# A three-part transformer block on one core: work of its first and last microseconds put on other engines, and filler matmuls

**Profile.** One profiled execution on the slowest core, in us unless ns is written; L12 is line 12 of the kernel. 1 busy time (PEld: TensorE's weight loads), 2 busy tenths in 40 slices (PEclk: granted clock), 3 DMA queues, 4 the chain that ended last, 5 costly groups with the idle time before them and its releaser, 6 DMA issues.

```text
span 833.3 us, 25750 instructions
## 1 busy us (share of the span) xinstructions
PE 774.8 (93%) x9848; PEld 563.7 (68%) x9848; DVE 689.7 (83%) x1722; ACT 645.6 (77%) x1401; POOL 644.8 (77%) x751
## 2 busy tenths in 40 slices
PE   2668999999999999999999999999999999999954
PEld 1244776677667776687677777687677777687842
DVE  6889968988889788897889888897978888899832
ACT  3676868787997879887997879877897879965634
POOL 2533878788888889879888789879889789877741
PEclk9779999999999999999999999999999999999986
DMA  7134344645263643546162443637163542847220
GB/s 201 20 64 91 92 104 75 132 93 127 27 155 65 118 91 66 129 88 146 28 154 64 105 91 64 143 79 153 29 140 67 117 91 53 154 95 126 40 52 13
DMA packets 98578, 77.95 MB, mean 94 GB/s; under 512 B 72814, under 2 KB 85232, under 8 KB 98456
## 3 DMA queue, kind: packets, MB, share of 16 engines
q1 hardware_dynamic: 97976, 74.73, 42.3%
q10 hardware_dynamic: 480, 1.57, 0.9%
HBM read 5.29 MB, written 2.10 MB: 9 GB/s over the span
## 4 chain that ended last, share of the span: by engine, by line
PE 81%; DVE 6%; ACT 5%; POOL 3%; issue 3%; DMA 1%; SPq 0%; ACTq 0%; DVEq 0%; POOLq 0%
PE ps L993 14%; PE ps L995 13%; PE ps L994 13%; PE ps L1140 8%; PE ps L1141 8%; PE ps L1114 7%; PE ps L1097 6%; PE ps L1142 3%; PE ps L1115 3%; POOL pt_l L797 2%; PE ps L1010 1%; PE ps L1122 1%; ACT qkn L896 1%; PE ps L1020 1%; DMA qk<-qkn 1%
## 5 line engine op out<-in xcount | busy, mean ns | idle before, releaser
L797 POOL TENSOR_TENSOR pt_l<-pt 128x512 f16<-128x512 f32 x368 | 322.3, 905 | 68.3 <-ACT pt L966 67.2
L1401 DVE TENSOR_REDUCE negm<-ps 128x1 f16<-128x512 f32 (+3 forms) x512 | 214.8, 484 | 22.6 <-PE ps L1115 21.3
L966 ACT ACTIVATE pt<-ps 128x512 f32<-128x512 f32 (+1 forms) x384 | 176.0, 534 | 42.7 <-PE ps L1142 35.0
L822 POOL TENSOR_TENSOR qkn<-qkn,rs 128x512 f32<-128x512 f32 (+1 forms) x128 | 128.4, 1030 | 32.1 <-ACT rs L907 31.9
L1140 PE MATMUL ps<-qk 128*128 128x512 f16 (+3 forms) x512 | 146.7, 299 | 0.0
L1141 PE MATMUL ps<-qk 128*128 128x512 f16 (+3 forms) x512 | 146.5, 299 | 0.0
L993 PE MATMUL ps<-v_buf,pt 128*128 128x65 f16 x1280 | 129.8, 193 | 2.7 <-issue 1.8
L994 PE MATMUL ps<-v_buf,pt 128*128 128x65 f16 x1280 | 129.8, 193 | 0.0
L995 PE MATMUL ps<-v_buf,pt_l 128*128 128x65 f16 x1280 | 129.5, 193 | 0.0
L993 PEld LDWEIGHTS ps<-v_buf,pt 128*128 128x128 bf16 x1280 | 118.0, 98 | 10.5 <-ACT pt L966 3.2
L1114 PE MATMUL ps<-qk 96*128 96x512 f16 (+3 forms) x512 | 116.5, 300 | 4.2 <-ACT qkn L896 1.9
(11 more groups left out here) (179 smaller groups left out, 2053.4 us busy)
## 6 DMA issues: line engine op xcount, KB each, us to landing
qk<-qkn SPq DMA_DIRECT2D x186, 256.0 KB, 4.0
x_in<-in_L_attn_x SPq DMA_DIRECT2D x8, 256.0 KB, 3.1
out<-x_out SPq DMA_DIRECT2D x8, 256.0 KB, 2.5
qk<-qkn ACTq DMA_DIRECT2D x6, 256.0 KB, 5.0
qk<-qk SPq DMA_DIRECT2D x1, 1024.0 KB, 9.7
qk<-gtt SPq DMA_DIRECT2D x64, 8.0 KB
qk<-nmt SPq DMA_DIRECT2D x64, 2.0 KB
y_hl<-ytt SPq DMA_TRANSPOSE x64, 3.1
```

The costliest lines, as they stand in the source:

```text
L797: g.tensor_tensor(pt_l[:, h % 2, c], pt[:, h % 2, c], pt_h[:, h % 2, c], ALU.subtract).then_inc(s_pt_l, 1)
L822: g.tensor_tensor(qk, qk, r.unsqueeze(4).broadcast_to([P, len(joint), 2, 2, D]), ALU.mult).then_inc(s_qkn, 1)
L966: a.activation(pt[:, h % 2, c], ps[:, j, 0:width], ACT.Exp).then_inc(s_exp, 1)
L1401: ins = d.tensor_reduce(negm[:, ib, h:h + 1], part.bank(s, i)[:, col:col + (ib + 1) * P], AX.X, ALU.max, negate=True)
```

**Starting point.**

| quantity | value |
|---|---|
| time, median of 3 | 833.84 us (833.21 to 834.99) |
| the profiled execution's own time | 835.25 us |
| its span in the trace | 833.3 us |
| PE busy | 774.8 us (93%) |
| DVE busy | 689.7 us (83%) |
| ACT busy | 645.6 us (77%) |
| POOL busy | 644.8 us (77%) |
| mean granted clock of TensorE | 0.975 |

**Reference program.**

```python
def reference(x, ...):                  # x: (8, 512, 128), float32
    x = x + 0.5 * ffn(layernorm(x), W1, b1, W2, b2, scale)
    x = x + attention(layernorm(x), Wq, Wk, Wv, Wproj, q_rms_w, k_rms_w, omega, u)
    x = x + 0.5 * ffn(layernorm(x), W1, b1, W2, b2, scale)
    return x

def ffn(x, W1, b1, W2, b2, scale):      # hidden width 512
    lt = x[:, 1:17]; even, odd = lt[:, ::2], lt[:, 1::2]
    m1 = outer products of even[:, :4] and odd[:, :4]     # a weight of its own for each sample
    m2 = outer products of even[:, 4:] and odd[:, 4:]
    h = gelu(x @ (W1 + scale * m1).T + b1)
    return h @ (W2 + scale * m2).T + b2

def attention(x, ...):                  # 16 heads of 64, causal
    q, k, v = rmsnorm(x @ Wq), rmsnorm(x @ Wk), x @ Wv
    gate = softplus(k . u / |u| / 8)
    bias = -(i - j) * softplus(omega) * slope * gate[j]
    return (softmax(q k' / 8 + bias) v) @ Wproj
```

**Change tried.**

- The zeroing of 64 partitions of qk1 goes from one VectorE memset ahead of the first statistics to four GpSimd memsets.
- For the norms of the first sample before "a" and "att", and of the last sample before "c" (`alone`), VectorE writes z from mean and inverse root itself, where ScalarE did with a shift that VectorE had computed. TensorE waits for each 128 tokens of z by themselves. The epsilon is added by the bias of ScalarE's Ln, and its memset and addition on VectorE go, for all samples.
- The low parts of the v and output weights are made by GpSimd from a copy that ScalarE scales (an added pass over each weight), where VectorE made them in one pass. The squares of u are made by GpSimd too.
- The last pair's y of the last sample is turned by four TensorE transposes ("yx"), and cut in two by ScalarE and VectorE. The other pairs go by DMA as before.
- Six runs of filler matmuls ("warm", 512 columns, 6 + 8 + 10 + 8 in the lead and 7 + 6 at the end), into a PSUM bank that nothing reads from at that time.
- The matmuls of the hidden layer in `shared` blocks no longer wait for the low part of W2; those of the output do.
- The list "tail" is emptied into "final", with pv 15 and yt 6 earlier in it, and the order of all lists is new. Lists of first and body are left out of the diff here.

```diff
--- before.py
+++ after.py
...
+            ("setup", NEXT), ("warm", 0, 6, NEXT), ("zt", "a", NEXT), ("m", "a", NEXT), ("h", "a", NEXT),
+            ("out", "a", NEXT), ("warm", 1, 8, NEXT), ("zt", "att", NEXT), ("qk", 0, 0, NEXT), ("qk", 0, 1, NEXT),
+            ("qk", 0, 2, NEXT), ("qk", 0, 3, NEXT), ("qk", 1, 0, NEXT), ("qk", 1, 1, NEXT), ("warm", 1, 10, NEXT),
+            ("qk", 1, 2, NEXT), ("warm", 0, 8, NEXT), ("qk", 1, 3, NEXT), ("t", 0, NEXT), ("gl", 0, NEXT),
+            ("t", 1, NEXT), ("v", 0, 0, NEXT), ("v", 0, 1, NEXT), ("gr", 0, NEXT), ("v", 0, 2, NEXT), ("t", 2, NEXT),
...
+            ("pv", 12, THIS), ("s", 14, THIS), ("pv", 13, THIS), ("s", 15, THIS), ("pv", 14, THIS), ("h", "c", LAST),
+            ("pv", 15, THIS), ("wp", 2, THIS), ("yx", THIS), ("out", "c", LAST), ("wp", 3, THIS),
+            ("warm", 3, 7, THIS), ("zt", "c", THIS), ("m", "c", THIS), ("warm", 2, 6, THIS), ("h", "c", THIS),
+            ("out", "c", THIS),
+        ],
...
+            ("ln1", "a", NEXT), ("sel", NEXT), ("setup", NEXT), ("zt", "a", NEXT), ("wq", 0, NEXT), ("m", "a", NEXT),
+            ("h", "a", NEXT), ("wq", 1, NEXT), ("wq", 2, NEXT), ("ln1", "att", NEXT), ("wo", NEXT),
+            ("zt", "att", NEXT), ("qk", 0, 0, NEXT), ("qk", 0, 1, NEXT), ("qk", 0, 2, NEXT), ("qk", 0, 3, NEXT),
...
+            ("ln1", "a", NEXT), ("ln2", "a", NEXT), ("setup", NEXT), ("zt", "a", NEXT), ("m", "a", NEXT),
+            ("gu1", NEXT), ("h", "a", NEXT), ("wq", 0, NEXT), ("add", "a", NEXT), ("ln1", "att", NEXT),
+            ("wq", 1, NEXT), ("ln2", "att", NEXT), ("gs", NEXT), ("zt", "att", NEXT), ("gu2", NEXT),
...
+            ("pl", 14, THIS), ("pv", 13, THIS), ("pl", 15, THIS), ("pv", 14, THIS), ("pv", 15, THIS),
+            ("wp", 2, THIS), ("yx", THIS), ("add", "c", LAST), ("wp", 3, THIS), ("ln1", "c", THIS),
+            ("ln2", "c", THIS), ("zt", "c", THIS), ("m", "c", THIS), ("h", "c", THIS), ("add", "c", THIS),
+        ],
+        "tail": [],
...
+            ("m", "a", NEXT), ("h", "a", NEXT), ("gsq", NEXT), ("gu1", NEXT), ("wvl", NEXT), ("gu2", NEXT),
+            ("wol", NEXT), ("qkn", 0, 0, NEXT), ("qkn", 0, 1, NEXT), ("qkn", 1, 0, NEXT), ("qkn", 1, 1, NEXT),
...
+            ("yt", 4, THIS), ("pl", 13, THIS), ("yt", 5, THIS), ("pl", 14, THIS), ("m", "c", LAST), ("pl", 15, THIS),
+            ("yt", 6, THIS), ("h", "c", LAST), ("m", "c", THIS), ("h", "c", THIS),
+        ],
+        "tail": [],
...
+        def alone(n, b):
+            return shared(n, b) or (n, b) == ("att", 0)
+
+        def shifts(n, b):
+            return b + 1 if n == "c" else b
...
+            for qd in range(4):
+                g.memset(qk1[:, :, :, :, :, :].bitcast(F32)[D:P, qd, :, 1, :, :], 0.0).then_inc(s_q1_zero, 1)
+            pool.wait_ge(s_q1_zero, 4)
...
+            def value_weights_lo(part, s, b):
+                pool.wait_ge(s_w_up, 1)
+                g.tensor_tensor(weight_pieces(wqkv_l)[2], weight_pieces(wld)[2], weight_pieces(wqkv_h)[2],
+                                ALU.subtract).then_inc(s_wv_lo, 1)
+
+            def out_weights_lo(part, s, b):
+                pool.wait_ge(s_wp_up, 1)
+                g.tensor_tensor(wp_l[:, :, :], wpl, wp_h[:, :, :], ALU.subtract).then_inc(s_wp_lo, 1)
+
+            def squares_of_u(part, s, b):
+                pool.wait_ge(s_unit, 96)
+                g.tensor_tensor(usq, ub, ub, ALU.mult).then_inc(s_uu, 1)
...
                 a.activation(weight_pieces(wqkv_h)[i], weight_pieces(wld)[i], ACT.Copy, scale=QKV_UP).then_inc(s_w_hi, 1)
+                if i == 2:
+                    a.activation(weight_pieces(wld)[i], weight_pieces(wld)[i], ACT.Copy, scale=QKV_UP).then_inc(s_w_up, 1)
...
                 a.activation(wp_h[:, :, :], wpl, ACT.Copy, scale=W_UP).then_inc(s_wp_hi, 1)
+                a.activation(wpl, wpl, ACT.Copy, scale=W_UP).then_inc(s_wp_up, 1)
...
-                a.activation(lnv[n][:, :], veps[n][:, :], ACT.Ln).then_inc(s_lnv[n], 1)
+                a.activation(lnv[n][:, :], mv[n][:, :, 1], ACT.Ln, bias=ln_eps[:, :]).then_inc(s_lnv[n], 1)
...
             def normalize(part, s, b, n):
+                if alone(n, b):
+                    return
                 src = {"a": x_in, "att": x_1, "c": x_2}[n]
-                act.wait_ge(s_shift[n], b + 1)
+                act.wait_ge(s_shift[n], shifts(n, b))
...
+            def last_y_hi(part, s, b):
+                part.full(act, ("wp", NP // 2 - 2, s[-1]))
+                part.full(act, s)
+                a.activation(y_hl[:, 1, 0, :], part.bank(s), ACT.Copy).then_inc(s_last_y_h, 1)
...
-                    pe.wait_ge(s_z[n], b * TB + (i + 1) * blocks)
                     part.room(pe, s, i)
                     for t in range(blocks):
+                        pe.wait_ge(s_z[n], b * TB + blocks * i + t + 1)
...
-                pe.wait_ge(s_w_l[n], pool_count(n, b, 2) + (1 if shared(n, b) else 2))
-                if shared(n, b):
-                    pe.wait_ge(s_w_l_dve, 1 if n == "a" else 2)
+                pe.wait_ge(s_w_l[n], pool_count(n, b, 2) + 1)
...
+                if shared(n, b):
+                    pe.wait_ge(s_w_l_dve, 1 if n == "a" else 2)
+                else:
+                    pe.wait_ge(s_w_l[n], pool_count(n, b, 2) + 2)
...
+            def turn_last_y(part, s, b):
+                pe.wait_ge(s_y, 2 * NP * B)
+                part.room(pe, s)
+                for t in range(TB):
+                    mm = pe.transpose(part.bank(s)[:, t * P:(t + 1) * P], ytok[:, 1, t, :], ident[:, :])
+                part.filled_by(mm, s)
+
+            def keep_clock(part, s, b, at, n):
+                if at > 1:
+                    pe.wait_ge(s_exp, H * B * 3)
+                for _ in range(n):
+                    pe.matmul(ps[:, 2, :], ident16[:, :], causal_t16[:, :].unsqueeze(1).broadcast_to([P, TB, P]), start=True, stop=True)
+
             def project_out(part, s, b, i):
 
-                for n in range(2):
-                    pe.wait_ge(s_y_turned[n], (b * NP // 2 + i + 1) * 16)
+                last = b == B - 1 and i == NP // 2 - 1
+                pe.wait_ge(s_y_turned[0], (b * NP // 2 + i + 1) * 16)
+                if last:
+                    part.taken(pe, ("yx", s[-1]))
+                else:
+                    pe.wait_ge(s_y_turned[1], (b * NP // 2 + i + 1) * 16)
                 if b == 0:
                     pe.wait_ge(s_wp_lo, 1)
                 part.room(pe, s)
...
-            def clear_rows(part, s, b):
-                d.memset(qk1[D:P, :, :, 1, :, :], 0.0).then_inc(s_q1_zero, 1)
...
-            def out_weights(part, s, b):
-                dve.wait_ge(s_wp_hi, 1)
-                d.scalar_tensor_tensor(wp_l[:, :, :], wpl, W_UP, wp_h[:, :, :], ALU.mult, ALU.subtract).then_inc(s_wp_lo, 1)
...
-                link(d.tensor_tensor(usq, ub, ub, ALU.mult))
+
+            def lengths(part, s, b):
+                dve.wait_ge(s_uu, 1)
...
-                d.memset(veps[n][:, :], LN_EPS)
                 for t in range(TB):
                     ins = d.bn_aggr(mv[n][:, t, :], stats[n][:, t, :])
-                link(ins)
-                d.tensor_tensor(veps[n][:, :], mv[n][:, :, 1], veps[n][:, :], ALU.add).then_inc(s_var[n], 1)
+                ins.then_inc(s_var[n], 1)
 
             def mean_shift(part, s, b, n):
                 dve.wait_ge(s_rstd[n], b + 1)
+                if alone(n, b):
+                    src = {"a": x_in, "att": x_1, "c": x_2}[n]
+                    for t in range(TB):
+                        d.tensor_scalar(z[n][:, t, :], src[:, t, :], mv[n][:, t, 0:1], rstd[n][:, t:t + 1], ALU.subtract,
+                                        ALU.mult).then_inc(s_z[n], 1)
+                        if t == 0 and n != "att":
+                            d.tensor_scalar(z_hl[0:ROWS, :], src[0:ROWS, 0, :], mv[n][0:ROWS, 0, 0:1], rstd[n][0:ROWS, 0:1],
+                                            ALU.subtract, ALU.mult).then_inc(s_z_h[n], 1)
+                    return
                 d.scalar_tensor_tensor(shift[n][:, :], mv[n][:, :, 0], -1.0, rstd[n][:, :], ALU.mult,
...
+            def last_y_lo(part, s, b):
+                part.full(dve, s)
+                dve.wait_ge(s_last_y_h, 1)
+                part.taken_by(d.tensor_tensor(y_hl[:, 1, 1, :], part.bank(s), y_hl[:, 1, 0, :], ALU.subtract), s)
...
```

More of the change, by code:

```diff
@@ new lines @@
+            ("nm", 2, THIS), ("a", 12, THIS), ("s", 7, THIS), ("pv", 6, THIS), ("zt", "att", NEXT), ("s", 8, THIS),
+            ("qk", 0, 0, NEXT), ("qk", 0, 1, NEXT), ("qk", 0, 2, NEXT), ("pv", 7, THIS), ("qk", 0, 3, NEXT),
+            ("a", 13, THIS), ("s", 9, THIS), ("a", 14, THIS), ("qk", 1, 0, NEXT), ("qk", 1, 1, NEXT),
+            ("pv", 8, THIS), ("qk", 1, 2, NEXT), ("a", 15, THIS), ("s", 10, THIS), ("v", 0, 0, NEXT),
+            ("qk", 1, 3, NEXT), ("nm", 3, THIS), ("v", 0, 1, NEXT), ("pv", 9, THIS), ("gl", 0, NEXT), ("t", 0, NEXT),
@@ new lines @@
```

(97 more changed lines are left out.)

274 lines of the change are left out of this document (89 added, 185 removed).

**Outcome.** The kernel now needs 1.7% less time.

| quantity | before | after |
|---|---|---|
| time, median | 834.08 us (833.21 to 834.99, 4 runs) | 819.24 us (818.62 to 820.98, 4 runs) |
| ratio after/before | | 0.9825, 95% interval 0.9807 to 0.9844 |
| span of the profiled execution | 833.3 us | 817.1 us |

The account below looks back on a forecast made before the run. TensorE was taken to bound the middle, and the path from engine to engine the two ends. Start 6 us and end 10 us make 16, minus 1 us for the middle: 833.8 - 15 = 819 us, range 811 to 827 us.

Parts of the forecast that it names:

- The middle has nothing to win; 1 us lost by new orders: Middle: TensorE is the limit without slack, so new orders can hardly win and may lose a little, counted as 1 us.
- The rival: Seven interleaved samples: new orders make TensorE wait 2.5 us more each, 17 us in all, about 836 us; chance of slower 0.03.
- The start gives 6 us: Start: 3 us from the memset, 1.5 us from epsilon step and z, 1.5 us from weight work and fillers.
- The 3.47 us memset ahead of the first statistics: Start: this memset leaves the chain for idle GpSimd; 3 us counted, as input and first weights must land anyway.
- z on VectorE in 0.8 us, and 1.5 us won with the epsilon step's end: Start: epsilon's 1.61 us and ScalarE's 1.66 us go, VectorE pays about 0.8 us, ScalarE adds weight copies; 1.5 us won.
- The last pair gives 5 us: End: TensorE transposes, a copy and a subtraction replace the 3.09 us DMA wait and 3.42 us more; 5 us won.
- The list: End: the new list makes pair 6's GpSimd work earlier; mentioned within the last pair's 5 us, without its own size.
- Fillers that hold the clock at the end, 3 us: End: final projection, transposes and hidden matmuls run at clock 0.50; fillers that hold the clock win about 3 us.
- The 1.5 us counted for less weight work and fillers at the start: Start: weight work taken off VectorE, and fillers against a clock of 0.72 from 50 to 65 us, win 1.5 us.
- z on VectorE and the shorter wait at the end, 2 us: End: z on VectorE together with the shorter wait for W2's low part wins about 2 us.

**Why the prediction was right in total and off in its parts.**

The main cause of the measured outcome is the end of the kernel. With everything at the end put back and only the start and the middle changed, the kernel took 830.2 us, 0.9943 of the time before (0.9922 to 0.9963), where the whole change takes 819.24 us, 0.9825. So the end won 9.8 us, by a shorter chain from the last sample's attention to the output: from the last y to the end of the span it was 31.4 us before and is 24.4 us after, and the last y itself is 9.2 us earlier, of which the first y of the last sample already had 3.1 us. The start with the middle won 4.7 us. Each figure has an uncertainty of about 2 us.

- **The middle has nothing to win; 1 us lost by new orders.** The first half was right: TensorE is busy for 298.6 of 300 us before and after. The loss did not come: from the first head's y to the first of the last sample it took 659.3 us before and 659.0 us after. The rival, orders that make TensorE wait 17 us more (7 times 2.5 is 17.5), is refuted by the same two numbers.
- **The start gives 6 us, 5 after the middle's loss.** 4.7 us were measured for the two together. Step by step it went otherwise. The 3.47 us memset ahead of the first statistics was counted with 3 us, and the first feed-forward weights were indeed ready 4.1 us earlier (their first operation at 12.83 instead of 16.91 us). But then VectorE waited 4.2 us for the load of the k norm's weight, which landed at 21.28 us; before, VectorE came to the same place at 21.19 us and did not wait. So all of the memset's gain was gone there. What was left at 25.45 us instead of 27.81, when the low parts of the hidden layer were done, 2.4 us, came from other work: three operations of 3.6 us together that now stood later or on GpSimd, less 1.1 us that the two hidden low parts took longer (3.96 us, 2.89 before).
- **z on VectorE in 0.8 us, and 1.5 us won with the epsilon step's end.** This step failed, for the attention norm. The 0.8 us came from no row. VectorE took 2.91 us for four operations, and one of them 2145 ns where the others took 333 to 335. The low part of the v weights, which the same change had given to GpSimd, ran from 29.82 to 32.93 us and held it up. With that one operation moved behind the next on GpSimd the four took 1.10 us, and the kernel 817.57 us (ratio 0.9794, 0.9779 to 0.9809). That is 2.6 us less than the changed kernel, more than the 1.8 us of the four operations; in the profiled execution the load of the k norm's weight also landed 1.1 us earlier and the granted clock from 12 to 34 us was 0.92 instead of 0.77, so the share of the swap itself is open. The epsilon step's 1.6 us before the change probably had the same source, by the time at which it ended: in the other samples the same 128x4 addition took about 326 ns, and in the first it took 1595 ns and ended at 33.57 us, when GpSimd's product for the gate weights (31.22 to 33.56 us) ended. By the Trainium skill, page "SBUF — State Buffer", section "Who interferes with whom", tensor_scalar can run in a two-port mode that contends with GpSimd, an operation with two SBUF inputs contends with a GpSimd instruction that reads SBUF, and whichever issues first holds the shared ports for its whole length while the other is blocked. The trace agrees, 2145 ns against 335 ns. The zeroing of qk1 on GpSimd had its price as well: while it ran (4.27 to 8.25 us), the four z operations of the first norm took 604 to 1103 ns each, where the same four in the last sample took 328 to 347 ns. No run took this collision away.
- **The last pair gives 5 us.** Probably put too high: with the pair sent by DMA again the kernel took 2.9 us more, with an uncertainty of 2 us. The prediction took the 3.09 us transfer and the 3.42 us behind it for the last pair's wait. The transfer at 800.93 us was that of the pair before the last (pair 6); the last one's (pair 7) began only at 804.23 us, inside the 3.42 us. Pair 6 goes by DMA after the change too, so only the later pair's path could go.
- **The list.** The new order of the last sample's stages was named only as the thing that brings pair 6 forward, and had no term. With the old lists for the last sample, all else changed, the kernel took 2.5 us more (ratio 0.9855, 0.9838 to 0.9871), with an uncertainty of 2 us. There GpSimd makes pair 6's low part at 795.85 us behind 3.99 us of hidden low parts; in the changed kernel at 791.05 us ahead of them.
- **Fillers that hold the clock at the end, 3 us.** The mechanism was right and the size is not shown in the time. The granted clock over the last 17 us is 0.97 with them, and 0.74 over the last 19.7 us without them. From the sum behind the last attention (x) to the output (x_out) it takes 14.90 us with and 17.06 us without them, in one execution each. The time without them was only 0.3 us more by the ratios, with an uncertainty of 2 us, so the 3 us counted lie above what the times show. The 1.5 us counted for less weight work and fillers at the start were not measured together. Without those fillers the kernel took 1.4 us more, ratio 0.9842 (0.9816 to 0.9869), with 2.7 us of uncertainty.
- **z on VectorE and the shorter wait at the end, 2 us.** With z by ScalarE and the longer wait for W2's low part put back the kernel took 1.3 us more by the ratios (0.9841, 0.9825 to 0.9857) and 3.0 us by the spans. Both agree with the forecast within the uncertainty.

What stays open: the four parts of the end, (the last pair's path, the order, the fillers, and z with the shorter wait), undone one at a time, cost 2.9, 2.5, 0.3 and 1.3 us, 7.0 in sum, by the times, and 3.2, 3.9, 2.6 and 3.0, 12.7 in sum, by the spans. Undone all together, they cost 9.8 us and 10.7 us. At 2 us of uncertainty for each, it cannot be said which part is the largest, nor whether they add up.

That the total of 819 us was met to 0.2 us is in part luck, as errors went both ways: the fillers at the end and probably the pair were put too high, the list had no term, and at the start the memset's gain was lost to the next load while other moved work and the middle's missing loss made up for it.

**What to carry to other kernels.**

Work that is moved to an idle GpSimd need not be free for VectorE, even when neither waits for the other by a semaphore: look at the longest of a group of like operations, not only at its mean, and see what GpSimd ran at that moment. When a piece is taken off the head of a chain, ask which load was just in time for the old pace, as it may now be waited for. At the end of a kernel that interleaves two samples, put what feeds the last transfer ahead of the older sample's leftovers on every engine.

**What the runs showed of the hardware.**

- A single 128x16 tensor_scalar on VectorE took 2.09 us in the changed kernel (38.00 to 40.09 us), while GpSimd's subtraction for the output weights ran (37.93 to 40.06 us). With the v weights' part in that place instead (35.07 to 37.19 us) it took 2.09 us again (from 35.14 us). Before the change, with GpSimd idle by then, the same operation took 0.17 us.
- GpSimd is held up too. Its subtraction for the v weights took 3.11 us where it began (29.82 us) during a VectorE operation with two inputs (29.59 to 30.94 us), and 2.12 us where it began ahead of VectorE's.
- Filler matmuls do not simply add clock. From 12 to 65 us, the time at the lower level, worked out from the stretches as length times twice the missing share (the clock has two levels, 1.00 and 0.50), was 20.8 us before the change, 20.1 us with 32 fillers, and 23.9 us in the changed kernel without them. Six more kernels with the changed kernel's start and fillers gave 13.6 to 20.5 us, one execution each; with the v weights' part moved it was 10.0 us.
- The same 13 end fillers do not hold the clock in every surrounding: with z made by ScalarE the granted clock from 800 to 817 us was 0.70, where it was 0.97 in the changed kernel.
